# Five layers of product, batch norm and relu run as two pipelines by chunks of 400 columns

### Which function is being tuned?

```python
def _bn(h, g, b):
    mu = h.mean(axis=0)
    var = h.var(axis=0)
    return (h - mu) * jax.lax.rsqrt(var + BN_EPS) * g + b
def _lin_bn_relu(h, W, b, g, be):
    return jax.nn.relu(_bn(h @ W + b, g, be))
agg = jax.ops.segment_sum(x[src], dst, num_segments=n)
h = x + agg
h = _lin_bn_relu(h, W1, b1, g1, be1)
h = _lin_bn_relu(h, W2, b2, g2, be2)
xc = jnp.concatenate([x, h], axis=1)
agg2 = jax.ops.segment_sum(xc[src], dst, num_segments=n)
h2 = xc + agg2
h2 = _lin_bn_relu(h2, W3, b3, g3, be3)
h2 = _lin_bn_relu(h2, W4, b4, g4, be4)
out = _lin_bn_relu(h2, W5, b5, g5, be5)
```

### Which lines change?

Each group of layers becomes one stage, `chain`, with its turn, its products, its batch norms and its turn back. The scale and relu of a layer is cut into chunks of 400 columns (`bend`): two chunks are done before the next product may start, and chunk j + 2 is done after the statistics of chunk j of the next layer. After the last layer all 8 chunks are bent, and VectorE then takes the tiles of the turn back, which has 4 buffers where it had 8. TensorE waits by chunk for ScalarE's half (`bent0`) and VectorE's half (`bent1`). The loops are written out where the product had a loop of its engine.

```diff
...
-            if stats is not None:
-                @block.vector
-                def _(dve):
-                    for j in range(NP // n):
-                        for m in range(mm):
-                            dve.wait_ge(stored, (j + 2) * mm + m + 1)
-                            dve.bn_stats(stats[:, m, j, :], dst[:, m, j * n:min((j + 1) * n, N)])
...
-                if relu:
-                    dve.sem_inc(scaled, 1)
-                    link(dve.tensor_scalar(fm[:, 1, :], fm[:, 1, :], scale[:, 1:2], shift[:, 1:2], ALU.mult, ALU.add))
-                    dve.tensor_scalar(fm[:, 1, :], fm[:, 1, :], 0.0, None, ALU.max)
...
-                if relu:
-                    act.wait_ge(scaled, 1)
-                    act.activation(fm[:, 0, :], fm[:, 0, :], ACT.Relu, bias=shift[:, 0:1], scale=scale[:, 0:1])
...
-        def lin_bn_relu(i, srcs, dst):
+        def layer(i, srcs, dst):
             wi = w[:, 2:4].rearrange("p a k n -> p (a k) n") if i == 2 else w[:, slot(i)]
-            product_fm(nc, f"l3g_w{i}", srcs, wi, dst, ACT.Identity, vec[:, i, 0], stats)
-            batchnorm_columns(nc, f"l3g_bn{i}", dst, vec[:, i, 1], vec[:, i, 2], scale, shift, stats, relu=True)
-        def halves(t):
-            return [t[:, k] for k in range(KD)]
+            return [t[:, k] for t in srcs for k in range(KD)], wi, dst, vec[:, i]
         layernorm(nc, "l3g_ln", c, x, rows, ahead=[[], loads])
         aggregate(nc, "l3g_agg", c, tables[0], rows, rows)
-        turn(nc, "l3g_t", rows, agg_x, c.ident)
-        settle(nc, "l3g_settle", c, 1)
         with Scope(nc, "l3ga") as q:
             h_fm = q.sb("h_fm", [P, KD, NP])
             h2_fm = q.sb("h2_fm", [P, KD, NP])
-            lin_bn_relu(0, halves(agg_x), h_fm)
-            lin_bn_relu(1, halves(h_fm), h2_fm)
-            unturn(nc, "l3g_u", h2_fm, rows, c.ident)
+            chain(nc, "l3g_mlp", c, rows, agg_x, [layer(0, [agg_x], h_fm), layer(1, [h_fm], h2_fm)], h2_fm, rows)
         aggregate(nc, "l3g_agg2", c, tables[0], rows, rows)
         with Scope(nc, "l3gb") as q:
             h_fm = q.sb("h_fm", [P, KD, NP])
             agg_h = q.sb("agg_h", [P, KD, NP])
-            turn(nc, "l3g_t2", rows, agg_h, c.ident)
-            lin_bn_relu(2, halves(agg_x) + halves(agg_h), h_fm)
-            lin_bn_relu(3, halves(h_fm), agg_x)
-            lin_bn_relu(4, halves(agg_x), h_fm)
-            unturn(nc, "l3g_u2", h_fm, x, c.ident, add=True)
-def unturn(nc, tag, fm, nm, ident, add=False):
+            chain(nc, "l3g_mlp2", c, rows, agg_h, [layer(2, [agg_x, agg_h], h_fm), layer(3, [h_fm], agg_x),
+                                                   layer(4, [agg_x], h_fm)], h_fm, x, add=True)
+def chain(nc, tag, c, nm, fm, layers, last, to, add=False):
+    n = 400
+    nj, nl, ahead = NP // n, len(layers), 2
+    pairs = -(-T // 2)
     with Scope(nc, tag) as s:
-        pt = s.ps("pt", [P, 8, 512])
-        with stage(nc, tag, "turned", "out") as (block, turned, out):
+        stats = s.sb("stats", [P, KD, nj, 6])
+        mv = s.sb("mv", [P, KD, 2])
+        scale = s.sb("scale", [P, nl, KD])
+        shift = s.sb("shift", [P, nl, KD])
+        acc = s.ps("acc", [P, 2, KD, 512])
+        pt = s.ps("pt", [P, 4, KD, 2 * P])
+        with stage(nc, tag, "turned", "out", "done", "stored", "stat", "eps", "root", "scaled", "step", "bent0", "bent1", "unturned",
+                   "back") as (block, turned, out, done, stored, stat, eps, root, scaled, step, bent0, bent1, unturned, back):
+            def chunk(i, j):
+                return (i * nj + j) * KD
+            @block.sync
+            def _(sp):
+                sp.wait_ge(c.loaded[1], c.n_loaded[1])
             @block.tensor
             def _(pe):
+                turn_tiles(pe, nm, pt, c.ident, turned, out)
+                pe.wait_ge(c.loaded[1], c.n_loaded[1])
+                for i, (srcs, w, dst, vec) in enumerate(layers):
+                    kk = w.shape[1]
+                    for j in range(nj):
+                        if i == 0:
+                            pe.wait_ge(out, -(-(j + 1) * n // (2 * P)))
+                        else:
+                            pe.wait_ge(bent0, (i - 1) * nj + j + 1)
+                            pe.wait_ge(bent1, (i - 1) * nj + j + 1)
+                        for m in range(KD):
+                            at = chunk(i, j) + m
+                            if at >= 2 * KD:
+                                pe.wait_ge(stored, at - 2 * KD + 1)
+                            for k in range(kk):
+                                ins = pe.matmul(acc[:, j % 2, m, 0:n], w[:, k, m * P:(m + 1) * P], srcs[k][:, j * n:(j + 1) * n],
+                                                start=(k == 0), stop=(k == kk - 1))
+                            ins.then_inc(done, 1)
                 for t in range(T):
-                    if t >= 8:
-                        pe.wait_ge(out, t - 7)
+                    at = (nl - 1) * nj - (-(t + 1) * P // n)
+                    pe.wait_ge(bent0, at)
+                    pe.wait_ge(bent1, at)
+                    if t >= 4:
+                        pe.wait_ge(back, t - 3)
+                    else:
+                        pe.wait_ge(out, pairs)
                     for k in range(KD):
-                        last = pe.transpose(pt[:, t % 8, k * P:(k + 1) * P], fm[:, k, t * P:(t + 1) * P], ident[:])
-                    last.then_inc(turned, 1)
+                        ins = pe.transpose(pt[:, t % 4, 0, k * P:(k + 1) * P], last[:, k, t * P:(t + 1) * P], c.ident[:])
+                    ins.then_inc(unturned, 1)
+            @block.scalar
+            def _(act):
+                def bend(i, j):
+                    dst = layers[i][2]
+                    act.activation(dst[:, 0, j * n:(j + 1) * n], dst[:, 0, j * n:(j + 1) * n], ACT.Relu, bias=shift[:, i, 0:1],
+                                   scale=scale[:, i, 0:1]).then_inc(bent0, 1)
+                copy_turned(act, pt, fm, turned, out)
+                for i, (srcs, w, dst, vec) in enumerate(layers):
+                    for j in range(nj):
+                        for m in range(KD):
+                            act.wait_ge(done, chunk(i, j) + m + 1)
+                            act.activation(dst[:, m, j * n:(j + 1) * n], acc[:, j % 2, m, 0:n], ACT.Identity, bias=vec[:, 0, m:m + 1]
+                                           ).then_inc(stored, 1)
+                        if i and j + ahead < nj:
+                            bend(i - 1, j + ahead)
+                    act.wait_ge(eps, i + 1)
+                    act.activation(scale[:, i], scale[:, i], ACT.Sqrt).then_inc(root, 1)
+                    act.wait_ge(scaled, i + 1)
+                    for j in range(ahead if i + 1 < nl else nj):
+                        bend(i, j)
             @block.vector
             def _(dve):
+                link = Link(dve, step)
+                def bend(i, j):
+                    at = layers[i][2][:, 1, j * n:(j + 1) * n]
+                    link(dve.tensor_scalar(at, at, scale[:, i, 1:2], shift[:, i, 1:2], ALU.mult, ALU.add))
+                    dve.tensor_scalar(at, at, 0.0, None, ALU.max).then_inc(bent1, 1)
+                for i, (srcs, w, dst, vec) in enumerate(layers):
+                    for j in range(nj):
+                        for m in range(KD):
+                            dve.wait_ge(stored, chunk(i, j) + m + 1)
+                            dve.bn_stats(stats[:, m, j, :], dst[:, m, j * n:min((j + 1) * n, N)]).then_inc(stat, 1)
+                        if i and j + ahead < nj:
+                            bend(i - 1, j + ahead)
+                    dve.wait_ge(stat, chunk(i + 1, 0))
+                    for k in range(KD):
+                        link(dve.bn_aggr(mv[:, k, :], stats[:, k].rearrange("p b s -> p (b s)")))
+                    dve.tensor_scalar(scale[:, i], mv[:, :, 1], 1e-5, None, ALU.add).then_inc(eps, 1)
+                    dve.wait_ge(root, i + 1)
+                    link(dve.reciprocal(scale[:, i], scale[:, i]))
+                    link(dve.tensor_tensor(scale[:, i], scale[:, i], vec[:, 1], ALU.mult))
+                    link(dve.tensor_tensor(shift[:, i], mv[:, :, 0], scale[:, i], ALU.mult))
+                    link(dve.tensor_tensor(shift[:, i], vec[:, 2], shift[:, i], ALU.subtract))
+                    dve.sem_inc(scaled, 1)
+                    for j in range(ahead if i + 1 < nl else nj):
+                        bend(i, j)
                 for t in range(T):
-                    dve.wait_ge(turned, t + 1)
+                    dve.wait_ge(unturned, t + 1)
                     if add:
-                        dve.tensor_tensor(nm[:, t, :], pt[:, t % 8, 0:D], nm[:, t, :], ALU.add).then_inc(out, 1)
+                        dve.tensor_tensor(to[:, t, :], pt[:, t % 4, 0], to[:, t, :], ALU.add).then_inc(back, 1)
                     else:
-                        dve.tensor_copy(nm[:, t, :], pt[:, t % 8, 0:D]).then_inc(out, 1)
```

(23 more changed lines are left out.)

### Where does the old version spend its time?

How to read it: one execution, slowest core, us unless ns; L and a number is a source line. 1 busy time by engine, 2 the same in 40 slices (tenths; PEclk the granted TensorE clock), 3 DMA queues, 4 the chain that set the end, 5 groups by cost and what they waited for, 6 DMA issues and landing times. The chain is left out here.

```text
span 5640.0 us, 59050 instructions
## 1 busy us (share of the span) xinstructions
PE 4343.9 (77%) x18690; PEld 2858.5 (51%) x18690; DVE 3237.3 (57%) x6093; ACT 2113.4 (37%) x4158; POOL 1227.8 (22%) x1488
## 2 busy tenths in 40 slices
PE   1448346996684989969998899899698397989777
PEld 1335234775111767757776222322577365757467
DVE  7867235113897559841213898897697345454433
ACT  0003113113784035522222788788555111020322
POOL 1566666660220001100000111210011110000055
PEclk9869678998787989979999899899899698999889
DMA  8205233116443655420001444443353334635077
GB/s 347 112 1 168 89 115 105 38 38 204 153 158 130 205 182 190 147 52 0 0 0 43 144 155 137 156 157 105 141 196 127 116 112 130 219 122 170 24 201 218
DMA packets 453233, 720.20 MB, mean 128 GB/s; under 512 B 113846, under 2 KB 255539, under 8 KB 446941
## 3 DMA queue, kind: packets, MB, share of 16 engines
q1 hardware_dynamic: 402124, 674.29, 36.2%
q0 software_dynamic: 31152, 22.08, 1.6%
q10 hardware_dynamic: 19680, 20.48, 1.2%
HBM read 587.11 MB, written 134.25 MB: 128 GB/s over the span
## 5 line engine op out<-in xcount | busy, mean ns | idle before, releaser
L1450 PE MATMUL l2g_a_agg_acc<-all_x,l2g_a_h 128*65 128x512 f32 (+1 forms) x1400 | 644.5, 585 | 23.8 <-ACT l2g_a_agg_flat L1475 21.1
L428 POOL DMA_INDIRECT table<-first_count,first_cell x416 | 448.1, 1077 | 395.1 <-DVE first_cell L376 148.8
L1547 DVE SCALAR_TENSOR_TENSOR all_x<-all_x,l2g_a_agg_counts 128x512 f32<-128x512 f32 (+1 forms) x700 | 404.7, 626 | 121.7 <-ACT all_x L1498 121.3
L1487 ACT ACTIVATE l2g_a_agg_z<-l2g_a_agg_z 128x512 f32<-128x512 f32 (+1 forms) x700 | 344.3, 538 | 141.2 <-PE l2g_a_agg_z L1430 115.9
L1498 ACT ACTIVATE all_x<-l2g_a_agg_z 128x512 f32<-128x512 f32 (+1 forms) x700 | 353.7, 569 | 0.1
L2030 DVE SCALAR_TENSOR_TENSOR all_x<-l1f_moe_py,l1f_gate,all_x 128x256 f32 x200 | 96.7, 484 | 437.3 <-PE l1f_moe_py L1987 437.3
L883 PE MATMUL l3g_agg_acc<-l3g_agg_halves,l3g_agg_exact 128*128 128x512 f32 x1250 | 304.1, 398 | 51.4 <-DVE l3g_agg_exact L936 46.5
L1450 PEld LDWEIGHTS l2g_a_agg_acc<-all_x,l2g_a_h 128*65 128x65 f32 x1400 | 169.7, 144 | 284.7 <-issue 206.6
L1681 PE MATMUL l1g_gat_agg_acc<-l1g_gat_h,l1g_gat_agg_p 128*128 128x257 f32 x1250 | 283.4, 386 | 21.1 <-DVE l1g_gat_agg_p L1768 14.2
L1681 PE MATMUL l2g_b_agg_acc<-l2g_b_h,l2g_b_agg_p 128*128 128x257 f32 x1250 | 284.0, 387 | 19.6 <-DVE l2g_b_agg_p L1768 12.8
L2014 ACT ACTIVATE l1f_moe_hid<-l1f_moe_ph,l1f_vec 128x640 f32<-128x640 f32 x160 | 141.4, 883 | 413.2 <-PE l1f_moe_ph L2001 413.2
(11 more groups left out here) (804 smaller groups left out, 9265.1 us busy)
## 6 DMA issues: line engine op xcount, KB each, us to landing
l3g_agg_counts<-table SPq DMA_DIRECT2D x250, 320.0 KB, 3.4
l2g_a_agg_counts<-table SPq DMA_DIRECT2D x300, 256.0 KB, 4.3
table<-counting_eye_rows SPq DMA_DIRECT2D x25, 1600.0 KB, 37.3
l0g_agg_counts<-table SPq DMA_DIRECT2D x125, 320.0 KB, 4.9
l1g_agg_counts<-table SPq DMA_DIRECT2D x125, 320.0 KB, 3.5
l2g_a_mask<-far SPq DMA_DIRECT2D x50, 800.0 KB, 4.4
l1g_gat_agg_counts<-table SPq DMA_DIRECT2D x150, 256.0 KB, 3.9
l2g_b_agg_counts<-table SPq DMA_DIRECT2D x150, 256.0 KB, 4.0
```

What stands on the lines that cost most here:

```text
L428: pool.indirect_dma_start(self.table, bass.IndirectOffsetOnAxis(ap=self.cell[:, b, p:p + 1], axis=0), self.count(b, p), None, bounds_check ...
L1450: pe.matmul(to, rhs(t, r * per + h), p[:, u % n_p, 0:n], start=(t == 0), stop=(t == nt - 1), skip_group_check=True).then_inc(summed, 1)
L1487: act.activation(z[:, u % nz, 0:n], z[:, u % nz, 0:n], ACT.Relu, scale=1.0 - SLOPE).then_inc(bent, 1)
L1547: dve.scalar_tensor_tensor(out=w, in0=w, scalar=1.0, in1=counts[:, b % n_counts, 0:n], op0=ALU.min, op1=ALU.mult).then_inc(weighted, 1)
```

### What were the times without the change?

| what | value |
|---|---|
| median of 3 runs | 5644.97 us |
| the profiled execution: its time / its span | 5642.05 us / 5640.0 us |
| TensorE busy, share of the span | 4343.9 us, 77% |
| VectorE / ScalarE busy | 3237.3 us, 57% / 2113.4 us, 37% |
| the two layers: first transpose to the last copy out of the turn back | 4926.70 to 5010.46 us |
| the three layers: first transpose to the last sum out of the turn back | 5181.45 to 5317.14 us |
| TensorE idle before the product of layer 3 (after the turn) | 1.81 us |
| TensorE idle before the products of layers 4 and 5 | 8.28 and 8.29 us |
| TensorE idle before the turns back, after layers 2 and 5 | 7.82 and 9.08 us |

### What was predicted before the run?

TensorE was taken to set the pace during products and idle between them. Savings of 11.7 at gaps, 4.2 at fronts and 1.0 of slow start, less 3.8 at ends, gave 13 us: 5632 us, range 5621 to 5643.

### Did it help?

The kernel needs nearly the same time, 0.35% less.

| kernel | median us | runs | ratio to the kernel before, 95% interval |
|---|---|---|---|
| before | 5645.3 | 6 | |
| changed | 5623.9 (5618.43 to 5638.84) | 6 | 0.9965 [0.9954, 0.9976] |
| changed, measured once more | 5624.45 (5618.86 to 5636.13) | 5 | 0.996 [0.9947, 0.9974] |

The change makes the kernel about 21 us faster, 0.4% by the medians; the third row was measured beside 21 runs of the kernel before with a median of 5645.25 us. The profiled execution was the slowest of its six, 5638.84 us with a span of 5637.1 us, so the spans of the two profiles (5640.0 and 5637.1) must not be subtracted; the changed stretches can be. From the first transpose to the last result, the two layers take 78.1 us where they took 83.8, the three layers 124.7 where they took 135.7: 16.6 us less.

A forecast was written before the change was run, and what follows sets the result against it.

The forecast's parts named there:

- the gaps: TensorE's idle time between products: about 4.4 us instead of 8.27 to 8.29, 3.9 saved three times, 11.7 us.
- the fronts: Before layers 1 and 3: gaps of 2.4 and 1.8 us between turn and product vanish, 4.2 us saved.
- the ends: After each pipeline's last product: VectorE scales all chunks before its first copy, losing about 1.9 us each, 3.8 in all.
- one meeting of the engines: Between two products: one point where the engines wait for each other goes, 0.3 us saved.
- slow start: Layer 1's product, 23.45 us against 21.5 for half of layer 3's: 1 us counted as saved.
- The eight bends: At each end: VectorE's scaling of all 8 chunks takes about 7 us instead of 3.8 before its first copy.
- The products behind the shorter gaps: Later products: the gaps stay long enough for TensorE to start at its lower clock again.
- The spare in the steady part: Inside products: VectorE needs 2.1 us per chunk against TensorE's 2.69, and chunk j + 2 is ready 0.4 us early.
- the rival: Layers 2, 4, 5: TensorE stalls over 0.7 us before 18 chunks, clock falls, about 25 us; slower by over 0.2%: 0.04.

### Why was the prediction right, and where its sum was short?

**The outcome.** A time of 5632 us was forecast, 13 us less than before, with 0.58 for faster by over 0.2%; the changed kernel took 5623.9 and 5624.45 us in two sets, about 21 us less. The main cause is that TensorE's three waits between products fell from 8.27, 8.28 and 8.29 us to 4.34 each: 11.8 us of the 16.6 that the trace shows in the two changed pipelines (219.5 to 202.8 us). Term by term the forecast's 13 us become 16.6: the gaps and the fronts came within 0.2 us of their terms, the ends cost 2.7 us less than forecast, and the later products brought 0.9 that no term held.

**The gaps between the products.** Forecast was 4.4 us, by a first chunk ready 0.9 us after the shift of the batch norm and one meeting of the engines (0.3 us) less. It measured 4.34 us, but the terms as stated don't give 4.4: 3.6 us up to the shift, less 0.3, and 0.9 make 4.2. In the trace of layer 2 the shift ends 3.2 us after the product (3.6 before), the first chunk is bent, that is scaled and cut off at zero, 1.04 us later (4970.40 to 4971.44), and the product starts 0.10 us behind it. In the kernel before 0.75 us lay between the last scaling and the product (4967.24 to 4967.99), where every engine met the others and the product's loop began; that 0.65 us of saving had no term of its own. The chunks and the merging share the gain. With every layer scaled whole but in one stage the gap was 7.33 us, so the chunks give 3.0 of the 3.9 us, and what went with the separate stages (the two meetings and the loop) 0.9. The totals bear it out: with twelve more layers in the second pipeline the form by chunks was 40.7 us faster than the whole form, where 15 boundaries at 3.0 less 3.6 at the ends make 41.4. Scaled whole in one stage, the kernel's two pipelines still took only 206.6 us. So in the net gain the merging is the larger part, 12.9 of the 16.7 us: it brings the 2.8 us at the gaps, the fronts and part of the ends. The chunks save 9.0 us at the gaps and give 3.6 back at the ends; of these 5.4 us only 3.8 show between the two kernels, since the first turn happened to be 1.6 us faster (7.04 us for 8.64) in the one without chunks.

**The fronts.** Forecast were 4.2 us of gap and 1.0 of slow start; the trace has 3.1 up to the start of the products and 1.9 in the first products, 5.0 in all. The gaps vanished in full (2.43 and 1.81 us), but in the two layers the transposes took 8.64 us and not 7.14, at a granted clock of 0.64 and not 0.79, while the product behind them fell from 23.45 to 21.66 us. In this kernel the slow start was moved more than it was saved, so the two halves of the forecast missed in opposite directions and their sum came out by luck. With only the last layer of each pipeline scaled whole, the same front took 7.18 us of transposes and 21.66 of product, so the move isn't a property of the fused front. With the turns put back into their own stages gaps of 1.55 and 1.41 us came back, the pipelines took 205.3 us, 2.5 more, and the kernel 5630.98 us. The rest of the old gaps, 1.3 us, went with a settling stage and the product's loop, which that kernel leaves out as well.

**The ends: the step that was mis-sized.** A loss of 1.9 us at each, 3.8 in all, was forecast; measured were +1.3 and -0.3, 1.1 in all. The eight bends took 6.4 us (0.80 each), not 7: each bend starts 0.08 us before the second operation of the last one ends. And the kernel before waited 1.57 us ahead of layer 5's batch norm where it waited 0.31 elsewhere; the two ends were priced as if they were alike, though TensorE's idle time before the turns back was 7.82 and 9.08 us. Direction and mechanism hold at the first end. At the second the change lost nothing against the kernel before, and the cost of the chunks shows only against the merged form: with only the last layers scaled whole, VectorE's copies began 1.8 us sooner after the statistics at each end. The Trainium skill, in "VectorE: DVE Perf Modes", section "The TRN2 errata — SBUF-src ops pay a fixed extra latency per instruction", says that a VectorE operation whose source lies in SBUF pays a fixed latency each time, so that many small tiles pay it once per tile and one large tile pays it once. This trace agrees: the pair of operations takes 0.48 + 0.37 = 0.85 us at 400 columns and 1.95 + 1.83 = 3.78 at 3200, an eighth of which is 0.47.

**The later products.** The products behind the shorter gaps were forecast to start at the lower clock all the same, and did: 23.43 us at a granted 0.93 after a gap of 4.34, 21.66 us at 1.00 with no gap. Gaps of 7.33 us, with twelve more layers and every layer scaled whole, gave 23.39, so the shorter gap hardly changed the clock. The later products took 0.9 us less in sum, which no term held; single ones went 0.8 us down and 0.1 up.

**The spare in the steady part.** Forecast was a bend of chunk j + 2 that ends 2.2 us after the product of chunk j, 0.4 us in time (2.69 less 2.2 is 0.5). In layer 2 it ended 2.0 us after, 0.7 in time. No stall shows inside a product; the rival, 18 stalls and a total of 5657 us, did not happen.

**What isn't explained.** The forecast sum of 13 us stands against 16.6 in the pipelines, 14.8 in the block (an untouched aggregation took 2 us longer, in both profiles of the changed kernel), and 21 in the medians. Even 14.8 us are more than the 0.2% that the forecast asked for (11.3 us), so the direction doesn't hang on the part that stays unexplained. Both profiled executions of the changed kernel were the slowest of their sets: they entered the block 10.6 and 8.1 us late, after one stage of identical code had taken 10.0 and 13.3 us longer (538.8 and 542.1 us for 528.8), in part at a granted clock of 0.95 and 0.96 and not 1.00. The kernel with the turns in their own stages had the same block, 564.9 us, and lost nothing ahead of it; its profiled execution took 5628.02 us, still 4 more than the changed kernel's median. Where the unprofiled executions of the changed kernel gained the rest was not measured, so the cause of those 6 us stays open.

### What carries over to other kernels?

Where a global statistic separates two products, the wait between them is a chain: last eviction, statistics, scale, first chunk. Cutting what follows the statistics into chunks shortens only its last link (here 3.8 us to 0.9), and merging the stages takes the meetings off (here 0.9 us at each wait, with the product's loop written out). Where the engine that scales is also the one that copies the result out next, each chunk pays its fixed cost on the path; one whole operation was shorter there, by 1.8 us at each end in the trace.

To price a saving of 0.1 to 0.3%, read the changed stretch in both traces and add the same stretch several times over in a pair of kernels; the difference of two medians carries the scatter of all the untouched stages.

### What did the runs show of the hardware?

TensorE's clock was the one surprise. After the aggregation the transposes of the turn ran mostly at the lower level in the changed kernel (granted 0.64, 8.64 us; again 8.61 in its second profile) and at 0.80 in the one with the turns in their own stages (7.05 us), both behind the same idle time of 2.8 us. A gap of 1.55 us ahead of layer 1's product left it at the higher level (granted 1.00, 21.76 us), one of 2.43 us in the kernel before went with a slow start (granted 0.93, 23.45 us). With twelve more layers, by chunks, one product in five took 24.8 us while the others took 23.2 to 23.4, each behind the same wait of 4.34 us; with the same layers scaled whole, behind waits of 7.33 us, all the late ones took 23.39. The slow stretches lie in other places in each kernel: a group of 123 aggregation matmuls took 28.4 us at most places, 29.99 at one and 31.07 at another. The experts' stage of the fourth block, whose code is the same in every kernel, took 528.8 us in the quickest profile and 542.2 in the slowest.
